# First loads in a new order: x of batch 0 behind the first four weight tiles, and TensorE's first wait split

## What was changed

TensorE waits at first for the constants, the first transfer of weights (tiles 0 to 3) and x of batch 0. That x is now issued right behind those weights. The other weights are waited for ahead of tile 4 of batch 0, the other x ahead of batch 1. SyncE waits until x of batch 0 has landed before it issues the fills and copies. Two semaphores are new, and the bases of two that are used again later are lowered by what no longer counts into them.

```diff
@@ renewed semaphores
-                ("w_in0", "m_in", 256), ("w_in1", "t_out", 128), ("xr_in0", "xload", 64),
-                ("xr_in1", "wload", 48), ("oo_out0", "g_out", 64), ("oo_out1", "vt_out", 64)):
+                ("w_in0", "m_in", 256), ("w_in1", "t_out", 128), ("xr_in0", "xload", 48),
+                ("xr_in1", "wload", 32), ("oo_out0", "g_out", 64), ("oo_out1", "vt_out", 64)):
@@ SyncE
             sp.dma_start(cst[:], a["cst"]).then_inc(s["consts"], 16)
             for c in range(3):
-                sp.dma_start(wproj[:, 4 * c:4 * c + 4], a["wproj"][:, 4 * c:4 * c + 4]).then_inc(s["wload"], 16)
-            for b in range(B):
+                sp.dma_start(wproj[:, 4 * c:4 * c + 4], a["wproj"][:, 4 * c:4 * c + 4]).then_inc(s["wload" if c else "w_first"], 16)
+                if c == 0:
+                    sp.dma_start(xin[:, :, 0:T], a["x"][:, :, 0:T]).then_inc(s["x_first"], 16)
+            for b in range(1, B):
                 sp.dma_start(xin[:, :, b * T:(b + 1) * T], a["x"][:, :, b * T:(b + 1) * T]).then_inc(s["xload"], 16)
             sp.wait_ge(s["ini"], 5)
+            sp.wait_ge(s["x_first"], 16)
             for b in range(B):
                 prepare_sync(sp, b)
@@ TensorE
             pe.wait_ge(s["consts"], 16)
-            pe.wait_ge(s["wload"], 48)
+            pe.wait_ge(s["w_first"], 16)
+            pe.wait_ge(s["x_first"], 16)
@@
             for b in range(B):
-                pe.wait_ge(s["xload"], 64)
+                if b:
+                    pe.wait_ge(s["xload"], 48)
@@
                 for c in range(NQKV):
+                    if b == 0 and c == 4:
+                        pe.wait_ge(s["wload"], 32)
                     pe.wait_ge(s["conv_ok"], NQKV * b + c + 1)
                     proj(c, 6 + c % 2, s["conv_mm"])
```

More of the change, by code:

```diff
@@ L230, in build @@
         f_dh f_ds f_hh f_hl xh_ok xl_ok tw_in th_ok tl_ok ab_ok sum_mm sc_ok tq_ok t_g t_u t_s
-        t_up t_act t_dn ach2 dch2 dch3""".split()
+        t_up t_act t_dn w_first x_first ach2 dch2 dch3""".split()
         names += [f"f_gin{i}" for i in range(4)] + [f"f_din{i}" for i in range(4)] + ["cw_in0", "cw_in1"] + [f"bc_in{q}" for q in range(2)]
```

## The computation

```python
x = L0_attn_x                                   # (4, 512, 512)
qk = x @ qk_w.T
vg = x @ vg_w.T
q, k = (qk[..., :KEY_DIM], qk[..., KEY_DIM:])
v, g_out = (vg[..., :VAL_DIM], vg[..., VAL_DIM:])
q = _causal_dwconv_silu(q, q_conv_w)            # likewise k and v, 4 taps along time
beta = jax.nn.sigmoid(x @ b_w.T + b_bias + beta_bias) * 2.0
g = -jnp.exp(A_log) * jax.nn.softplus(x @ a_w.T + dt_bias)
o = _gated_delta_rule(q, k, v, g, beta)         # 512 dependent steps per head
```

## Where the time went without the edit

| | before |
|---|---|
| median of 3 runs | 3573.55 us (3564.75 to 3577.44) |
| the profiled execution | 3556.71 us, its span 3554.9 us |
| granted TensorE clock, mean of the span | 0.903 of full speed |
| busy: PE, DVE, ACT, POOL | 78%, 65%, 35%, 29% of the span |
| chain that ended last | PE 44%, DVE 29%, issue 14%, ACT 7%, DMA 3% |

### Its profile

The page is one execution under the profiler, slowest core; times in us unless marked ns, Lnnn a source line. Parts: engine busy times, 40 slices in busy tenths (PEclk is TensorE's granted clock), DMA queues, the critical chain, the costliest instruction groups (busy, mean ns, idle before and its releaser), DMA issues.

```text
span 3554.9 us, 30862 instructions
## 1 busy us (share of the span) xinstructions
PE 2762.9 (78%) x10802; PEld 1650.7 (46%) x10802; DVE 2312.5 (65%) x2269; ACT 1242.4 (35%) x1663; POOL 1023.5 (29%) x516
## 2 busy tenths in 40 slices
PE   5888805888588999998747768778796778688887
PEld 2333704666345799986312223223332323376665
DVE  3555274666564566665489998999899997622222
ACT  3333000000122255543345544544544332333333
POOL 0000802333111200032054645545454553021111
PEclk9888957999798999999979979988998999899998
DMA  5332911000411466652134434544344456000000
GB/s 175 104 98 80 81 17 45 0 0 0 166 70 63 163 241 236 244 189 92 48 94 125 137 106 143 139 116 127 121 136 113 125 158 217 27 1 12 12 5 19
DMA packets 230911, 359.46 MB, mean 101 GB/s; under 512 B 88432, under 2 KB 106864, under 8 KB 225168
## 3 DMA queue, kind: packets, MB, share of 16 engines
q1 hardware_dynamic: 224816, 328.67, 33.2%
q0 software_dynamic: 5120, 16.78, 1.3%
q10 hardware_dynamic: 864, 12.58, 0.8%
HBM read 304.26 MB, written 65.27 MB: 104 GB/s over the span
## 4 chain that ended last, share of the span: by engine, by line
PE 44%; DVE 29%; issue 14%; ACT 7%; DMA 3%; SPq 1%; POOL 1%; PEldq 0%; PEld 0%; DVEq 0%; POOLq 0%; ACTq 0%
DVE arena L1157 12%; DVE arena L1164 6%; PE psum L2060 5%; PE psum L1680 4%; PE psum L1681 3%; PE psum L2164 2%; PE psum L2158 2%; DVE tmpA L1999 2%; PE psum L1423 2%; PE psum L1425 2%; PE psum L1424 2%; PE psum L387 2%; PE psum L394 1%; PE psum L1668 1%; PE psum L1669 1%
## 5 line engine op out<-in xcount | busy, mean ns | idle before, releaser
L607 POOL TENSOR_TENSOR arena<-arena 128x1024 f32<-128x1024 f32 x256 | 629.1, 2459 | 672.4 <-DVE arena L1164 383.6
L1573 PE MATMUL psum<-arena,cst 128*128 128x512 f32 x1024 | 547.6, 666 | 290.8 <-DVE arena L1164 257.4
L1157 DVE TENSOR_TENSOR_SCAN arena<-psum,arena 128x512 f32<-128x512 f32 x512 | 596.0, 1204 | 29.9 <-POOL arena L607 19.6
L800 ACT ACTIVATE psum<-arena,negA 128x512 f32<-128x512 f32 x512 | 351.3, 690 | 644.9 <-DVE arena L1157 644.5
L1573 PEld LDWEIGHTS psum<-arena,cst 128*128 128x128 f32 x1024 | 193.8, 205 | 631.2 <-DVE arena L1164 396.1
L1761 POOL TENSOR_TENSOR arena<-arena,cst 128x1024 f32<-128x1024 f32 x96 | 200.0, 2098 | 690.8 <-DMA v_tok<-arena 355.1
L1164 DVE TENSOR_TENSOR arena<-arena 128x1024 f32<-128x1024 f32 x256 | 371.0, 1449 | 0.0
L1518 PE MATMUL psum<-arena 128*128 128x512 f32 x512 | 239.0, 613 | 31.5 <-DVE arena L1127 19.9
L1680 PE MATMUL psum<-r 128*128 128x512 f32 x512 | 209.9, 410 | 33.4 <-ACT arena L888 23.6
L2060 PE MATMUL psum<-arena 128*128 128x512 f32 x384 | 191.9, 658 | 49.8 <-DMA arena<-in_x 25.2
L1271 DVE TENSOR_TENSOR r<-arena,r 128x512 fp32r<-128x512 f32 x64 | 44.2, 692 | 266.7 <-ACT r L893 266.7
(11 more groups left out here) (272 smaller groups left out, 5337.2 us busy)
## 6 DMA issues: line engine op xcount, KB each, us to landing
arena<-bc_scr SPq DMA_DIRECT2D x256, 512.0 KB, 4.9
arena<-w_exp SPq DMA_DIRECT2D x23, 1408.0 KB, 6.1
arena<-in_inw SPq DMA_DIRECT2D x32, 512.0 KB, 4.7
arena<-in_gu SPq DMA_DIRECT2D x24, 512.0 KB, 5.4
x_scr<-arena SPq DMA_DIRECT2D x23, 512.0 KB, 6.6
arena<-in_dn SPq DMA_DIRECT2D x23, 512.0 KB, 6.9
arena<-x_scr SPq DMA_DIRECT2D x23, 512.0 KB, 7.6
o_scr<-arena SPq DMA_DIRECT2D x23, 512.0 KB, 5.8
```

Source lines behind the costliest of these rows:

```text
L607: nc.gpsimd.tensor_tensor(dB[:, k % 4], du[:, j:j + 2], BC[:, k % RING, 0].unsqueeze(1).broadcast_to([P, 2, T]), ALU.mult).then_inc(s["db_ ...
L800: nc.scalar.activation(psum[:, 2 + t], dt[:, b % 2, j + t], ACT.Exp, scale=negA2[:, at:at + 1]).then_inc(s["da_ok"], 1)
L1157: v.tensor_tensor_scan(dB[:, k % 4, t], psum[:, 2 + t], dB[:, k % 4, t], 0.0, ALU.mult, ALU.add).then_inc(s["sc"], 1)
L1573: ins = mm(psum[:, t], ident, dB[:, k % 4, t], start=(n == 0), stop=(n == NS - 1))
```

## A guess before measuring

The prediction took loads to bound the kernel's start; starting TensorE at 11.4 instead of 25.2 us saves 13.8 us, 3573.55 - 13.8 = 3559.8 us. It predicted 3560 us, range 3550 to 3572 us.

## Timing with the edit

About level: a run takes 0.33% less time than it did.

| | before | after |
|---|---|---|
| median | 3573.55 us (3562.53 to 3583.00, 17 runs) | 3562.55 us (3552.87 to 3569.88, 17 runs) |
| ratio of the times | | 0.9967, 95% interval 0.9956 to 0.9978 |
| span of the profiled execution | 3554.9 us | 3560.8 us |
| TensorE's first matmul starts | 25.18 us | 14.20 us |

The kernel became faster by 11.0 us by the medians, or 11.8 us by the ratio (3573.55 × 0.0033; 7.9 to 15.7 by its interval). The two profiled executions stand the other way round. That of before lies under all 17 times of its kernel (3556.71 us against 3562.53 us at the least), so the spans of the two profiles are no measure of the change; the stages have to be compared.

What follows compares the result with a forecast made beforehand.

Steps and rivals of the forecast that it cites:

- the end follows: Behind TensorE's start everything is released by events, so the earlier start should reach the kernel's end: 3573.55 - 13.8 = 3559.8 us.
- the loads bound the start: At the kernel's head, the chain of waits runs through the last transfer of x; TensorE's first matmul starts at 25.18 us.
- a start 13.8 us earlier: At the head: first weights land at 8.5 us, x of batch 0 2.9 us later; TensorE starts at 11.4, not 25.2 us.
- No new wait took anything back: Behind the start: other weights land by about 16.5 us, needed at 41 us; other x by about 25 us, before batch 1.
- A lower granted clock: Rival on TensorE's 44% of the chain: clock 2% below 0.903 costs about 31 us, giving 3591 us; chance of slower 0.04.

## Review

### Why the time fell by what it did

**Main cause: TensorE's first matmul starts 10.98 us earlier (25.18 to 14.20 us), because it waits for its first bytes alone, and the end follows as far as the times can show.** The time fell by 11.0 us by the medians and by 11.8 us by the ratio (7.9 to 15.7 by its interval). That 11.0 and 10.98 us agree so closely is chance: two sets of runs of the kernel before had medians of 3573.55 and 3569.42 us. With TensorE made to wait for all loads again, in the new order, the gain was gone (ratio 1.0008, 0.9993 to 1.0023, start at 26.84 us). With the new waits and the old order TensorE started at 17.50 us, and a gain was there again (ratio 0.9979, 0.9966 to 0.9992). So the gain comes with the early start and not from the place of the transfers in the queue. What the new order adds, a start at 14.20 instead of 17.50 us, is read from the traces: the times of the two kernels are too close to show it.

**That the loads bound the start was right.** Before, the chain of waits ran through the last transfer of x, which landed at 25.14 us, and nothing else on the chain delayed TensorE's first matmul.

**The size of the step was off: a start 13.8 us earlier was forecast, 10.98 us were there in the traces.** The forecast let TensorE start at 11.4 us, in the moment when x of batch 0 would land; it started at 14.20 us. The term that failed is this start, in two parts:

- x of batch 0 landed at 13.16 us, 1.8 us late: the first weights landed at 8.9 instead of 8.5 us, and x 4.26 instead of 2.9 us behind them. The forecast added up whole transfers, as if one ended before the next began. But 4.09 MB had been moved when x landed, 0.84 MB more than the three transfers up to it hold. With the other loads held back x landed at 11.19 us. In two other kernels with the same loads in the same order it landed at 11.96 and 12.67 us, so some of the 1.8 us is chance, and how much stays open. The Trainium skill, "DMA: Bandwidth & Descriptors", section "Why a DMA increments its semaphore by 16 and not by 1", has it that a transfer runs on up to 16 engines that finish independently, and that only the full count says that all has landed. By that rule the last engine to finish sets the landing, while the others can have gone on to later transfers; the 0.84 MB agree with it, though no run here shows single engines.
- 1.04 us lay between the landing and the first matmul, and the forecast had no term for them. They are TensorE's six opening semaphore increments. Before, they stood behind the wait for the weights and ahead of the wait for x, so they were done while x was still under way, and the gap was 0.04 us. The split of the wait put them behind the last landing. Moved ahead of the waits, they left a gap of 0.09 us.

The interval of the ratio, 7.9 to 15.7 us, would hold 13.8 us as well. That the step was smaller is read from the traces and not from the times. That the forecast of 3560 us lies so near the measured 3562.55 us is in part luck: it was counted from the median of three runs, which happened to be that of all 17.

**No new wait took anything back, as forecast.** The last weights landed at 18.3 us, against about 16.5 us forecast and 43.94 us at which the stretch with tile 4 began. The other loads of x were down by about 26 us, and batch 1 began at 97.13 us, 83 us behind TensorE's start and not some 90 as forecast, which changes nothing. The projections from the first matmul on took 333.5 us before and 333.2 us after.

**A lower granted clock did not undo the gain.** A clock 2% lower, at a cost of about 31 us, was forecast as the strongest way to a slower kernel. The mean was 0.903 before and 0.901 in the profile after. It was 0.900 to 0.904 in the 17 runs after and 0.900 to 0.908 in 23 runs of before. On average that is 0.9015 against 0.9034, or 0.2% lower; at the forecast's price this would cost some 3 us, which the times neither show nor exclude.

**The two profiles alone would have misled.** The span after is 5.9 us longer than the span before, in spite of the 11 us won at the start. In seven profiles, of this and of nearly the same kernels, three stages far behind the change vary by 8 to 13 us. The unchanged kernel, profiled twice, gave 3554.9 and 3562.0 us; its stretch from the last matmul of the routed experts to the next layer's first convolution took 157.8 and 163.1 us, and 171.0 us in the profile of the change. A wait of 9.58 us in that stretch after the change does not come from the change: the second profile of the unchanged kernel has two of the kind there, of 4.38 and 4.22 us. The stage of attention's output was some 7 us shorter in both profiles of the kernel before than in five of changed kernels (277 against 284 us on average). If the change cost this in every run, 4 us of the 11 would be left, while the interval of the ratio begins at 7.9 us. So a change of 0.3% has to be read at its own stage and confirmed by many runs.

### What to carry to other kernels

At a start that is bound by loads, ask for each engine which bytes its first instruction needs, and wait for these alone; with the loads left where they were, this alone gave 7.7 of the 11 us of earlier start. Issue those bytes first, but reckon the landing by what the queue moves altogether, not by the transfer's own size. When a wait is split or moved, look at what stands between it and the first real instruction: small bookkeeping that was hidden under the old wait now stands behind the last landing.

### What the runs showed of the hardware

- Six semaphore increments in TensorE's queue cost 0.95 us (a gap of 1.04 us with them behind the last wait, 0.09 us with them ahead), 0.16 us each on average.
- Transfers in one queue overlap: 0.84 MB of later ones had been moved when x of batch 0 landed at 13.16 us. With nothing behind it, it landed at 11.19 us, one execution each.
- Three kernels with the same loads in the same order landed the same transfer up to 1.2 us apart, at 11.96, 12.67 and 13.16 us.
